# Down products of one expert dealt out behind the gate-up products of the next

### What does this kernel compute?

```python
x = x + tanh(g_xattn[0]) * _L0_xattn_ref(_layernorm(x), itok, ctx, ctx, ctx)
x = x + tanh(g_ffn[0]) * _L0_ffn_ref(_layernorm(x), gate_weight, Wg, Wu, Wd, Sg, Su, Sd)
...
# in _L0_ffn_ref: T=2048 tokens, H=512, E=64 experts, M=352, CAPACITY C=192 slots, 6 experts a token
buf = zeros((E * C, H)).at[slot].set(x[tok]).reshape(E, C, H)
g = einsum('ech,emh->ecm', buf, Wg)
u = einsum('ech,emh->ecm', buf, Wu)
out = einsum('ecm,ehm->ech', silu(g) * u, Wd).reshape(E * C, H)
y = sum(out[slot].reshape(T, K, H) * topk_w[..., None], axis=1)
```

### Which lines change?

The down products of expert e-1 are issued during the gate-up of expert e: one after each of the 16 pairs of tiles 0 and 1, and one more at the end of each of these tiles. The 96-column tile (tile 2) is computed as three direct products of 192 columns summed in one PSUM range, so it has no copy and no add; SiLU and the product read it from PSUM. The turns of e+1 stand behind tile 0. ScalarE and VectorE get a new order, in which the activation of tile 2 and the scaled evictions of e-1 come in step e; the weight split has separate semaphores for gate-up and down weights, and the loads, gathers and adds are moved to match. The core of the diff (ScalarE's new order, then TensorE's):

```diff
-            def stepC(e, par, more):
+            def stepC(e, par, back, more):
+                if back:
+                    silu(e - 1, 1 - par, 2)
...
+                if more:
+                    hi_gu(e + 1, 1 - par, 0)
+                if back:
+                    hi_act(e - 1, 1 - par, 2)
+                if more:
+                    for k in range(1, KH):
+                        hi_gu(e + 1, 1 - par, k)
+                keep_x_lo(e, par, 0)
+                if more:
                     hi_x(e + 1, 1 - par, 0)
+                    hi_x(e + 1, 1 - par, 1)
+                silu(e, par, 0)
+                hi_d(e, par, 0)
+                hi_act(e, par, 0)
+                hi_d(e, par, 1)
+                hi_d(e, par, 2)
+                keep_x_lo(e, par, 1)
+                if back:
+                    scaled(e - 1, 1 - par, 0)
+                silu(e, par, 1)
+                if back:
+                    scaled(e - 1, 1 - par, 1)
+                hi_act(e, par, 1)
...
+            def down_product(e, par, n):
+                m, c, t = n // 6, n // 3 % 2, n % 3
+                pa, pb = ((0, 0), (0, 1), (1, 0))[t]
+                r = MT[m]
+                if n == 0:
+                    pe.wait_ge(s_wdl, 3 * (e + 1))
+                    if not isinstance(e, int) or e > 0:
+                        pe.wait_ge(s_ot, 2 * e)
...
+                if n % 6 == 0:
+                    pe.wait_ge(s_alo, 3 * e + m + 1)
+                ins = mm(PS[0:HC, 4 + c, :], actC[0:r, par, pa, m, c * HC:(c + 1) * HC],
+                         w_part(par, pb, WGU + m * H, H, r), start=(m == 0 and t == 0), stop=(m == 2 and t == 2))
...
+            def gate_up_whole(e, par, m, back):
+                b0 = cbank(par, m).start
+                if not isinstance(e, int) or e > 0:
+                    if m == 0:
+                        pe.wait_ge(s_cg, 2 * e)
+                    else:
+                        pe.wait_ge(s_cac, 3 * e)
+                for u in range(2):
+                    for k in range(KH):
...
+                        mm(PS[:, b0 + u, 0:2 * CAP], w_part(par, 0, lo, P),
+                           xT[:, par, k, :, :].rearrange("p t n -> p (t n)"), start=(k == 0), stop=False)
+                        last = mm(PS[:, b0 + u, 0:CAP], w_part(par, 1, lo, P), xT[:, par, k, 0, :],
+                                  start=False, stop=(k == KH - 1))
...
+                        if back:
+                            down_product(e - 1, 1 - par, 9 * m + 4 * u + k)
+                if back:
+                    down_product(e - 1, 1 - par, 9 * m + 8)
+
+            def gate_up_rest(e, par):
+                b0 = cbank(par, 2).start
+                pe.wait_ge(s_cg, 2 * e + 1)
+                for u in range(2):
+                    for k in range(KH):
+                        lo = k * 2 * M + u * M + 2 * P
+                        for pa, pb in ((0, 0), (0, 1), (1, 0)):
+                            last = mm(PS[0:MT[2], b0 + u, 0:CAP], w_part(par, pa, lo, MT[2]), xT[:, par, k, pb, :],
+                                      start=(k == 0 and pa == pb), stop=(k == KH - 1 and pa == 1))
+                last.then_inc(s_cgu, 1)
+
+            def stepC(e, par, back, more):
                 pe.wait_ge(s_xlo, 2 * (e + 1))
+                gate_up_whole(e, par, 0, back)
                 if more:
                     turn_x(e + 1, 1 - par)
+                gate_up_whole(e, par, 1, back)
+                gate_up_rest(e, par)
...
+            stepC(E - 1, 1, True, False)
+            for n in range(18):
+                down_product(E - 1, 1, n)
```

More of the change, by code:

```diff
@@ L233, in build @@
         acC = c_("acC", [P, 3, CAP], F32)
-        guC = c_("guC", [P, 3, 2, CAP], F32)
+        guC = c_("guC", [P, 2, 2, CAP], F32)
         c_ = region(hTg_at)
         actC = c_("actC", [P, 2, 2, 3, CAP], F32R)
-        xlC = c_("xlC", [P, 3, 2, CAP], F32)
+        xlC = c_("xlC", [P, 2, 2, CAP], F32)
         ot = c_("ot", [HC, 2, 2, H], F32)
@@ L298, in build @@
         s_xg = [sem(f"expert_rows_loaded{i}") for i in range(2)]
-        s_whi, s_wlo = sem("w_hi"), sem("w_lo")
+        s_wgh, s_wgl = sem("gateup_w_hi"), sem("gateup_w_lo")
+        s_wdh, s_wdl = sem("down_w_hi"), sem("down_w_lo")
         s_tx, s_xhi, s_xlo = sem("x_turned"), sem("xT_hi"), sem("xT_lo")
@@ L389, in _, with load_gu, load_d @@
             b2_load(1, 1)
-            def load_w(e, par):
-                first_two = isinstance(e, int) and e < 2
-                wait_apart(sp, s_wlo, 0 if first_two else 7 * (e - 2) + KH)
+            def load_gu(e, par):
+                if not isinstance(e, int) or e > 1:
+                    wait_apart(sp, s_wgl, KH * (e - 1))
                 o = par * WE
                 sp.dma_start(raw[:, o:o + WGU], wgu[bass.ds(e, 1)].rearrange("o p n -> (o p) n")).then_inc(s_raw[par], 16)
-                wait_apart(sp, s_wlo, 0 if first_two else 7 * (e - 1))
+            def load_d(e, par):
+                if not isinstance(e, int) or e > 1:
+                    wait_apart(sp, s_wdl, 3 * (e - 1))
+                o = par * WE
                 sp.dma_start(raw[:, o + WGU:o + WGU + 2 * H], wdA[bass.ds(e, 1)].rearrange("o p n -> (o p) n")).then_inc(s_rawd[par], 16)
@@ L414, in _ @@
                     sp.wait_ge(s_over, 1)
-                    load_w(g - 4, g - 4)
+                    load_gu(g - 4, g - 4)
+                    load_d(g - 4, g - 4)
                 if g == 5:
@@ L429, in store_last @@
                 sp.dma_start(last_rows[bass.ds(e, 1), :], ot[HC - 1:HC, par, 1, :]).then_inc(s_last[par], 16)
-            for e in (2, 3):
-                load_w(e, e % 2)
-            store_last(0, 0)
+            load_gu(2, 0)
+            load_gu(3, 1)
+            load_d(2, 0)
             with sp.Fori(0, E // 2 - 2) as it:
                 for p in range(2):
-                    load_w(2 * it + 4 + p, p)
-                    store_last(2 * it + 1 + p, 1 - p)
-            for e in (E - 3, E - 2):
+                    load_gu(2 * it + 4 + p, p)
+                    load_d(2 * it + 3 + p, 1 - p)
+                    store_last(2 * it + p, p)
+            load_d(E - 1, 1)
+            for e in (E - 4, E - 3, E - 2):
                 store_last(e, e % 2)
@@ L561, in add_rows @@
                                             compute_op=ALU.add).then_inc(s_add, 16)
-            for e in range(2):
-                gather_rows(e + 2, e)
-                add_rows(e, e)
+            gather_rows(2, 0)
+            gather_rows(3, 1)
+            add_rows(0, 0)
             with pool.Fori(0, E // 2 - 2) as it:
@@ L567, in _ @@
                     gather_rows(2 * it + 4 + p, p)
-                    add_rows(2 * it + 2 + p, p)
-            add_rows(E - 2, 0)
-            add_rows(E - 1, 1)
+                    add_rows(2 * it + 1 + p, 1 - p)
+            for e in (E - 3, E - 2, E - 1):
+                add_rows(e, e % 2)
             for r in range(8):
@@ L673, in _, with hi_gu, hi_d @@
             stepB(NGRP - 1, 1, False)
-            def hi_w(e, par, k):
+            def hi_gu(e, par, k):
                 lo, n, r = W_CHUNKS[k]
-                if k == KH:
-                    act.wait_ge(s_rawd[par], (e - par) * 16 + 32)
[L680 to L685, removed]
+                if k == 0:
+                    act.wait_ge(s_raw[par], (e - par) * 8 + 16)
+                    if not isinstance(e, int) or e > 1:
+                        act.wait_ge(s_cgu, 3 * (e - 1))
+                nc.scalar.activation(w_part(par, 0, lo, n, r), raw[0:r, par * WE + lo:par * WE + lo + n], ACT.Copy).then_inc(s_wgh, 1)
+            def hi_d(e, par, i):
+                lo, n, r = W_CHUNKS[KH + i]
+                if i == 0:
+                    act.wait_ge(s_rawd[par], (e - par) * 16 + 32)
+                    if not isinstance(e, int) or e > 1:
+                        act.wait_ge(s_cd, 2 * (e - 1))
+                nc.scalar.activation(w_part(par, 0, lo, n, r), raw[0:r, par * WE + lo:par * WE + lo + n], ACT.Copy).then_inc(s_wdh, 1)
             def hi_x(e, par, b_):
@@ L692, in hi_x @@
                                      PS[:, b_, 0:2 * CAP].rearrange("p (k n) -> p k n", k=2), ACT.Copy).then_inc(s_xhi, 1)
-            def stepC(e, par, more):
-                if more:
[L696 to L715, removed]
-                if more:
[L717 to L725, removed]
@@ new lines, in keep_x_lo, with silu @@
+            def keep_x_lo(e, par, m):
+                act.wait_ge(s_cgu, 3 * e + m + 1)
+                if not isinstance(e, int) or e > 0:
+                    act.wait_ge(s_cg, 2 * e + m - 1)
+                nc.scalar.activation(xlC[:, m, :, :], PS[:, cbank(par, m), CAP:2 * CAP], ACT.Copy).then_inc(s_cxlc, 1)
+            def silu(e, par, m):
+                if m < 2:
+                    act.wait_ge(s_cg, 2 * e + m + 1)
+                    gate = guC[:, m, 0, :]
+                else:
+                    act.wait_ge(s_cgu, 3 * e + 3)
```

(177 more changed lines are left out.)

1 line of the change is left out of this document (removed).

### What did one profiled run look like?

How to read it: one execution, slowest core, us unless ns; L and a number is a source line. 1 busy time by engine, 2 the same in 40 slices (tenths; PEclk the granted TensorE clock), 3 DMA queues, 4 the chain that set the end, 5 groups by cost and what they waited for, 6 DMA issues and landing times.

```text
span 1199.7 us, 25556 instructions
## 1 busy us (share of the span) xinstructions
PE 1139.8 (95%) x7221; PEld 1002.3 (84%) x7222; DVE 867.0 (72%) x1935; ACT 735.6 (61%) x1499; POOL 497.6 (41%) x457
## 2 busy tenths in 40 slices
PE   4999979999999699999999999999999999999992
PEld 4788866999999688889888898888988889888881
DVE  7687754764323288888888888888888888888861
ACT  3222243222211278888888888888888888888851
POOL 4444310007777324444344443444434444344423
PEclk9999989999999899999999999999999999999997
DMA  4453250114435168888788888888888888898838
GB/s 173 149 186 121 88 208 24 54 54 133 133 125 143 50 214 273 256 259 260 242 270 261 255 261 247 271 255 257 260 248 272 257 258 263 246 272 258 258 48 140
DMA packets 70511, 240.03 MB, mean 200 GB/s; under 512 B 13391, under 2 KB 15567, under 8 KB 61582
## 3 DMA queue, kind: packets, MB, share of 16 engines
q1 hardware_dynamic: 38446, 169.60, 42.1%
q0 software_dynamic: 32032, 70.01, 23.3%
HBM read 193.25 MB, written 48.46 MB: 201 GB/s over the span
## 4 chain that ended last, share of the span: by engine, by line
PE 81%; POOL 8%; issue 4%; DVE 2%; DMA 2%; ACT 1%; SPq 0%; POOLq 0%; DVEq 0%; ACTq 0%
PE PS L1535 24%; PE PS L1552 22%; PE PS L1537 11%; POOL slot_token L532 7%; PE PS L1284 5%; PE PS L1286 5%; PE PS L1285 5%; PE PS L1477 4%; PE PS L1431 2%; PE PS L1390 1%; PE PS L1314 1%; PE PS L1341 1%; DMA rows<-x_rows 1%; PE PS L1382 1%; POOL out L577 1%
## 5 line engine op out<-in xcount | busy, mean ns | idle before, releaser
L1535 PE MATMUL PS<-xT,parts 128*128 128x384 f32 (+1 forms) x1536 | 433.4, 353 | 0.0
L1537 PE MATMUL PS<-xT,parts 128*128 128x192 f32 (+1 forms) x1536 | 386.8, 252 | 0.0
L559 POOL DMA_INDIRECT out<-ot,tokc x128 | 186.1, 1454 | 382.7 <-ACT ot L741 349.0
L1190 DVE TENSOR_TENSOR parts<-raw,parts 128x704 fp32r<-128x704 f32 (+2 forms) x448 | 336.8, 797 | 2.1 <-ACT parts L680 0.3
L680 ACT ACTIVATE parts<-raw 128x704 fp32r<-128x704 f32 (+2 forms) x448 | 299.9, 711 | 4.2 <-PE PS L1431 4.2
L1535 PEld LDWEIGHTS PS<-xT,parts 128*128 128x128 f32 (+1 forms) x1536 | 275.1, 179 | 11.3
L1552 PE MATMUL PS<-parts,actC 128*96 128x512 f32 (+1 forms) x1152 | 280.9, 397 | 0.0
L1537 PEld LDWEIGHTS PS<-xT,parts 128*128 128x128 f32 (+1 forms) x1536 | 278.5, 181 | 2.8
L1552 PEld LDWEIGHTS PS<-parts,actC 128*96 128x96 f32 (+1 forms) x1152 | 181.2, 162 | 71.9 <-DVE actC L1232 0.5
L544 POOL DMA_INDIRECT xg<-token_rows,gtok x128 | 134.5, 1051 | 66.7 <-issue 38.4
L532 POOL DMA_INDIRECT slot_token<-tok_id,slot_of x96 | 96.7, 1007 | 138.8 <-DVE slot_of L1111 109.9
(11 more groups left out here) (206 smaller groups left out, 1482.1 us busy)
## 6 DMA issues: line engine op xcount, KB each, us to landing
raw<-wgu SPq DMA_DIRECT2D x64, 1408.0 KB, 6.1
raw<-wdA SPq DMA_DIRECT2D x64, 512.0 KB, 6.6
raw<-wdB SPq DMA_DIRECT2D x64, 192.0 KB, 8.0
xrow<-x_rows SPq DMA_DIRECT2D x8, 1024.0 KB, 6.2
token_rows<-rows SPq DMA_DIRECT2D x4, 1152.0 KB, 12.0
raw<-ctxT SPq DMA_DIRECT2D x4, 1024.0 KB, 10.1
out<-xrow SPq DMA_DIRECT2D x8, 512.0 KB, 2.8
out<-fb POOLq DMA_DIRECT2D x8, 512.0 KB, 12.0
```

The costliest lines, as they stand in the source:

```text
L559: pool.indirect_dma_start(out, bass.IndirectOffsetOnAxis(ap=tokc[:, par, c:c + 1], axis=0), ot[:, par, c, :], None, bounds_check=T - 1, oo ...
L1190: v.tensor_tensor(w_part(par, 1, lo, n, r), raw[0:r, par * WE + lo:par * WE + lo + n], w_part(par, 0, lo, n, r).bitcast(F32), ALU.subtract ...
L1535: mm(PS[0:r, b0 + u, 0:2 * CAP], w_part(par, 0, lo, r), xT[:, par, k, :, :].rearrange("p t n -> p (t n)"), start=(k == 0), stop=False)
L1537: last = mm(PS[0:r, b0 + u, 0:CAP], w_part(par, 1, lo, r), xT[:, par, k, 0, :], start=False, stop=(k == KH - 1))
```

### How fast was the old version?

| | before |
|---|---|
| time, median of 3 runs | 1201.58 us (1199.18 to 1201.92) |
| span of the profiled execution | 1199.7 us |
| TensorE busy, whole span | 1139.8 us, 95% |
| TensorE busy, from 480 to 1110 us | 100%, granted clock 1.00 |
| VectorE, ScalarE, GpSimd busy, whole span | 72%, 61%, 41% |
| DMA share, from 480 to 1110 us | 0.83 to 0.86 |
| chain that ended last: TensorE | 81% of the span |
| of it lines 1535, 1552, 1537, 1477 | 24%, 22%, 11%, 4% |
| scaled eviction of a down sum on ScalarE (line 741) | 671 ns each, two an expert |

### What happened to the run time?

Change in run time: +19.1%.

The changed kernel takes 1434.28 us (median of 4 runs, 1419.41 to 1446.63) against 1201.01 us: 1.191 times the time before, 95% interval 1.185 to 1.197. The ratio leaves out the slowest run, more than 1.5% above the fastest. The forecast was 1183 us.

A forecast was written before the change was run, and what follows sets the result against it. The prediction took TensorE, busy all the time in the 64 expert steps, as the bound. From 1201.6 us it took 21 for hidden weight loads and added about 2 for stalls: 1183 us, range 1174 to 1198.

The forecast's parts named there:

- The premise that TensorE stays the bound in the new order: In the 64 expert steps TensorE is always busy at clock 1.00, filling 11.53 us; relieving ScalarE or VectorE gives nothing.
- The wide weight load hides behind the down product: In pairs on 128-column tiles, 21 ns of visible weight loading disappears per pair: 0.34 us per expert, 21 us over 63.
- Direct products of the 96-column tile change nothing: On tile 2, 24 direct matmuls of 192 columns at 87 ns take 2.09 us against 2.12: no change.
- The rival in which a short product stays at 116 ns: Tile 2 costs 2.78 us, 0.66 us more for 64 experts; kernel near 1223 us; no chance of its own given.
- A stall of 0.1 to 0.2 us an expert for ScalarE's evictions: Both scaled evictions of e-1 must end within about 2.4 us before e+1's first down product; stalls cost 6 to 12 us.
- The sum: Whole kernel: 1201.6 - 21 + about 2 for stalls = 1183 us, range 1174 to 1198.

### Why was the prediction wrong?

**The main cause.** The change took 1434.3 us instead of 1201.0 because it shortened two dependences, each of which runs through a DMA, to less than that DMA takes with its issue, so that engines which only feed TensorE came to set the step. With four buffers instead of two for the add indices, and the slot weights and gather indices written at the head of VectorE's step instead of in its middle, the same reordered products took 1191.8 us; 179.4 us came back with the buffers alone, and 63.1 us more with the place on top of them. The place alone did not help: with two buffers it took 1491.2 us (one run). GpSimd's new order, gathers of a later expert ahead of the adds, is not the cause by itself: put into the kernel before it took 1199.8 us, and the changed kernel with the old order took 1854.4 us (one run each).

*First dependence: eviction of expert e, add into the output, index buffer of e+2.* In the kernel before, the second eviction on ScalarE, the second add on GpSimd and the slot weights that reuse its index buffer on VectorE:

```profile
805.19 1.24 ACT L741 ACTIVATE ot<-PS,wcol 96x512 f32<-96x512 f32 x2
808.54 1.42 POOL L559 DMA_INDIRECT out<-ot,tokc  x1 [0.31 <-issue]
818.29 0.22 DVE L1205 TENSOR_SCALAR wcol<-xg,tg 96x2 f32 x1
```

The eviction ended at 806.43 us and the slot weights came at 818.29: 11.9 us for an issue at 808.54 and a landing 7.6 us later (median), some 2.2 us to spare. The change makes the evictions of e-1 wait until tile 1 of e is done, and puts the slot weights in mid-step. In a stretch of the kernel with four buffers, where VectorE waits for no add, the distance is 7.0 us: slot weights at 809.73, behind this eviction, which ended at 802.72:

```profile
802.05 0.67 ACT L734 ACTIVATE ot<-PS,wcol 96x512 f32<-96x512 f32 x1
```

In one step of the changed kernel the adds needed 12.4 us from the end of the eviction (891.08) until VectorE went on (903.53), and VectorE idled 5.11 us. As it works in program order, the sum and the SiLU behind the wait came late, TensorE's tile 0 after them, and the next eviction too. The gather indices came late with them, and in GpSimd's queue the next adds stand behind the gathers that need these indices, so that one late step can make the next late too.

*Second dependence: gather indices of e+2, gather, turns of e+2.* In the kernel before, the indices and the turns that use the gathered rows:

```profile
806.96 0.15 DVE L1137 TENSOR_SCALAR gtok<-list_T 96x2 uint32 x1
823.44 0.82 PE L1477 MATMUL PS<-ident,xg 96*128 96x96 f32 x8
```

That is 16.5 us. The change moves the turns from behind tile 2 to behind tile 0, and the indices to mid-step; 8.3 us are left, where the rows took about 10 us. In the kernel with four add buffers alone this wait lengthened the step by about 1.1 us (12.34 against 11.28 with both repairs).

**The premise that TensorE stays the bound in the new order, so that only TensorE's own terms and ScalarE's evictions had to be counted: this is the step that failed.** The prediction read 100% TensorE in the old order as a bound that holds under the new one, and followed only one dependence, from the eviction to the next down product on TensorE. The change moves loads, gathers and adds, and the prediction asked nothing of them. It did not follow the same eviction to the add, the add to its landing, and the landing to the index buffer; nor did it look at how far the indices now stand from the turns. All that its sum allowed for waiting was about 2 us; measured, TensorE was idle for 2.7 us a step on average.

**The wide weight load hides behind the down product, 21 ns a pair and 0.34 us a step: right in kind, a little too large.** With both repairs the step fell from 11.53 to 11.28 us. Its 16 wide pairs and 18 down products took 8.80 us before (4.58 and 4.22) and take 8.52 now (11.28 less 2.15 for tile 2 and 0.61 for the turns): 0.28 us, 17 ns a pair. The load ahead of a wide pair now starts with the down product, 0.23 us before its matmul (812.41 and 812.64 us), and is hidden. What the sum missed is that the first pair behind the turns takes 0.35 us (814.47 to 814.82) and not 0.26, which is enough for the difference. The Trainium skill, "TensorE: Matmul & The Clock Gate", section LDWEIGHTS, puts a weight load in ns at its columns divided by 1.2, by which 128 columns are estimated at 107 ns; the loads of the kernel before start 110 ns apart, which agrees.

**Direct products of the 96-column tile change nothing: right.** They take 2.15 us against 2.12. The rival in which a short product stays at 116 ns, 2.78 us in all, did not happen.

**A stall of 0.1 to 0.2 us an expert for ScalarE's evictions: not there with a free path.** In the kernel with both repairs TensorE shows no idle time from 600 to 800 us. The 0.53 us seen in the changed kernel came from the late SiLU.

**The sum.** With both repairs, 0.25 us over 62 steps is 15.5 us; measured are 9.9 us less than before (1191.8 against 1201.6, timed beside it). About 5 us go in the second expert's step, 16.3 us from tile 2 to tile 2 (429.98 to 446.30) instead of 11.28, where its first products and its rows are waited for and some products run slower. So even with the waits away the forecast of 1183 us was 9 us too low.

**Idle time, and a lower clock behind it.** In the changed kernel a step was 15.27 us. From 580 to 1180 us TensorE was idle for 106.5 of 600 us, 2.7 us a step; the other 1.3 us over the 11.28 of the repaired kernel go with a granted clock of 0.93 on average and 0.50 right behind a longer gap. In one such step three groups of a wide pair and a down product took 0.90 to 0.91 us each (908.15 to 910.87), where 0.49 is usual: 1.25 us more. How much the clock takes in all was not isolated.

### What carries over to other kernels?

When one engine is fully busy, a new order is bounded by the dependences that it shortens, not only by that engine's own work: for every buffer that is reused, measure the distance from the last reader's release to the next writer in the old trace, and compare it with the distance in the new order, DMA landing included. Here a double buffer that had 2 us to spare did not survive the later eviction and the earlier writer; a small buffer like the add indices was cheap to make four deep. The Trainium skill, "Perfetto Trace Analysis", section Identifying Performance Opportunities, says that the same gap repeated on the engine that should be saturated can mean too few buffers: the trace after agrees, with 33 waits of TensorE for the same sum from 600 to 1300 us, 92.7 us together.

### What did the hardware show that was not expected?

The landing of one and the same kind of add (96 rows of 2 KB, accumulated in memory) took very different times. From issue to landing, in the kernel before, in that kernel with GpSimd's gathers put ahead of the adds, and in the changed kernel:

```profile
DMA to landing us min/median/max: 6.7/7.6/8.2
DMA to landing us min/median/max: 4.2/4.6/5.4
DMA to landing us min/median/max: 4.3/5.4/12.0
```

In the changed kernel there are two cases. The issue of an expert's second add held GpSimd either for 1.45 us or for 3.75 to 3.94 us. Of the 45 from 610 to 1290 us 33 were long: after each of them VectorE had to wait before its slot weights, and went on 9.5 to 12.1 us after the issue (in one case an eviction came last); after the 12 short ones it never waited. That the shared DMA engines cause the long case was not shown: the next weight load was issued 2.7 to 2.9 us after the second add in the long and in the short cases alike, so this load alone does not tell them apart, and no run isolates the cause. What the landing decides is shown: GpSimd's gathers ahead of the adds cost nothing in the kernel before, where adds landed in 4.6 us, and in the loop of the changed kernel VectorE waited for adds that took about 10.
